# GRU recurrence: both biases as rows of the seed tile, waits moved between two products, setup over four banks and two queues

## The diff under test

Both biases become rows 96 to 127 of `gseed`, picked by extra ones in the one-hot tiles, so that `bias_unit` and the second seed product are gone. `gseed` has its own memory, and VectorE copies the bias rows to all 32 step places. In the step, two groups of waits move ahead of z's products. In the setup, four quarters go through four banks of their own, are split by ScalarE and VectorE, and are sent from SyncE's and GpSimd's queues.

```diff
-        gseed = whh[:].rearrange("p k n -> p (k n)").bitcast(BF16)
+        gseed = sb("gseed", [P, 2 * TC * QW], BF16)
...
-        R, NB, ZB, G = bank[0], bank[1], bank[2], bank[3:5]
+        R, NB, ZB, G = bank[0], bank[1], bank[2], bank[3:8]
...
+                sp.dma_start(brow[:], io["b_rows"]).then_inc(ldb, 16)
...
+                sp.dma_start(gseed[96:P, 0:QW], bpart[:]).then_inc(ldc, 16)
...
-                sp.wait_ge(split_lo, KC)
-                for j in range(AHEAD - 1):
-                    hand_out(j, j % 2, j // KC, j % KC)
+                for j in range(KC):
+                    sp.wait_ge(first_parts, j + 1)
+                    sp.dma_start(gseed[B * j:B * j + B, 0:TC * QW], parts[j][:, 0, :]).then_inc(seeds_first, 16)
...
+                hand_out(KC, 0, 1, 0)
...
-                def bias_unit(into, slot, first):
-                    nc.tensor.matmul(into[:, 0:QW], onesb[:], bias_row[:, bass.ds(slot * QW, QW)], start=first, stop=False)
...
-                def seed_n(at):
-                    seed(NB, 2, pick_in, at)
-                    nc.tensor.matmul(NB[:, 0:P], pick_hn[:].rearrange("p j c -> p (j c)"), bpart[:], start=False, stop=False)
...
                     recur(NB, n_done, 2, [(wlo, h_all, False), (whi, h_all, False)], t)
-                    recur(ZB, z_done, 1, [(whi, h_hi, False), (wlo, h_hi, False), (whi, h_lo_wide, False)], t)
+                    if s == 0:
+                        pe.wait_ge(xc_ready, i + 1)
+                        pe.wait_ge(q_kept, i + AHEAD)
                     if s == QS - 1:
                         pe.wait_ge(seeds_ld[0], (i + KC) // 2 * 48 + 48)
                         pe.wait_ge(seeds_ld[1], (i + KC + 1) // 2 * 48)
+                    recur(ZB, z_done, 1, [(whi, h_hi, False), (wlo, h_hi, False), (whi, h_lo_wide, False)], t)
                     pe.wait_ge(rT_done, t + 1)
                     seed(R, 0, pick, at)
                     pe.wait_ge(nT_done, t + 1)
-                    seed_n(at)
-                    if s == 0:
-                        pe.wait_ge(xc_ready, i + 1)
-                        pe.wait_ge(q_kept, i + AHEAD)
-                        bias_unit(G[0], slot, True)
-                    input_unit(G[0], xc, slot, s, False)
+                    seed(NB, 2, pick_in, at)
+                    input_unit(G[0], xc, slot, s, s == 0)
                     pe.wait_ge(zT_done, t + 1)
                     seed(ZB, 1, pick, at)
...
+                def main(j):
+                    act.wait_ge(unit_done, j * QS + QS)
+                    nc.scalar.copy(parts[j][:, 0, :], G[j][:, 0:QW]).then_inc(first_hi, 1)
+
+                def middle(j):
+                    act.wait_ge(first_rest, j + 1)
+                    nc.scalar.copy(parts[j][:, 1, :], rest0[j % 2][:]).then_inc(first_mid, 1)
...
+                split_state(0)
+                dve.wait_ge(ldc, 16)
+                nc.vector.tensor_copy(gseed[96:P, QW:].rearrange("p (t f) -> p t f", f=QW),
+                                      gseed[96:P, 0:QW].unsqueeze(1).broadcast_to([32, 2 * TC - 1, QW])).then_inc(c_done, 1)
+                split_state(1)
+                rest_of(0)
+                last_of(0)
...
-                for quarter in range(AHEAD - 1):
-                    for a in range(4):
-                        split_gates(quarter, quarter % 2, a, quarter // 2)
+                for j in range(KC):
+                    pool.wait_ge(first_parts, j + 1)
+                    for x in range(1, 3):
+                        at = 32 * x + B * j
+                        nc.gpsimd.dma_start(gseed[at:at + B, 0:TC * QW], parts[j][:, x, :]).then_inc(seeds_more, 16)
...
+                for a in range(4):
+                    split_gates(KC, 0, a, KC // 2)
```

More of the change, by code:

```diff
@@ L724, in gru @@
         rest = sb("gate_rest", [P, QW])
-        parts = [sb(f"parts{i}", [P, 3, QW], BF16) for i in range(2)]
+        parts = [sb(f"parts{i}", [P, 3, QW], BF16) for i in range(KC)]
+        rest0 = [sb(f"gate_rest_first{i}", [P, QW]) for i in range(2)]
         pick = sb("pick", [P, KC, 32], BF16)
         pick_in = sb("pick_in", [P, KC, 32], BF16)
[L728 to L736, removed]
+        brow = sb("brow", [2 * KC, QW])
+        bmid = sb("brow_mid", [2 * KC, QW])
+        bpart = sb("bpart", [2 * KC, 4, QW], BF16)
+        of_bias = sb("of_bias", [P, 2, KC])
+        pick_f = sb("pick_f", [P, KC, B])
         one = sb("pick_one", [P, 32])
@@ L751, in gru @@
             sem("ld"), sem("ldb"), sem("ldc"), sem("c_done"), sem("b_step"), sem("split_hi"), sem("split_lo"))
+        first_hi, first_rest, first_mid, first_parts, seeds_first, seeds_more = (
+            sem("first_hi"), sem("first_rest"), sem("first_mid"), sem("first_parts"), sem("seeds_first"),
+            sem("seeds_more"))
         q_kept, part_step, parts_ready, seeds_ld = (
@@ L778, in _ @@
             def _(sp):
[L779 to L784, removed]
+                sp.dma_start(brow[:], io["b_rows"]).then_inc(ldb, 16)
                 sp.dma_start(cond[:], io["condP"].rearrange("(k p) b -> p k b", p=P)).then_inc(ld, 16)
-                sp.dma_start(brow[:], io["b_hn"]).then_inc(ld, 16)
                 sp.wait_ge(b_step, 6)
[L788 to L791, removed]
+                sp.dma_start(gseed[96:P, 0:QW], bpart[:]).then_inc(ldc, 16)
                 for spent in self.spent:
@@ L800, in hand_out @@
                         sp.dma_start(gseed[at:at + B, bass.ds(par * (TC * QW), TC * QW)], parts[i][:, x, :]).then_inc(seeds_ld[i], 16)
-                sp.wait_ge(split_lo, KC)
-                for j in range(AHEAD - 1):
-                    hand_out(j, j % 2, j // KC, j % KC)
+                for j in range(KC):
+                    sp.wait_ge(first_parts, j + 1)
+                    sp.dma_start(gseed[B * j:B * j + B, 0:TC * QW], parts[j][:, 0, :]).then_inc(seeds_first, 16)
+                sp.wait_ge(seeds_first, 16 * KC)
+                sp.wait_ge(seeds_more, 16 * 2 * KC)
+                for i in range(2):
+                    sp.sem_inc(seeds_ld[i], 48 * KC // 2)
+                hand_out(KC, 0, 1, 0)
                 with sp.Fori(0, NCH // 2) as cc:
@@ L868, in _ @@
                 for quarter in range(AHEAD):
-                    if quarter == 0 or quarter == KC:
+                    if quarter % KC == 0:
                         pe.wait_ge(xc_ready, 1 + quarter // KC)
-                    if quarter >= 2:
-                        pe.wait_ge(q_kept, quarter - 1)
+                    if quarter == len(G):
+                        pe.wait_ge(first_rest, 1)
                     for k in range(QS):
[L874 to L878, removed]
+                        input_unit(G[quarter % len(G)], xc0 if quarter < KC else xc, (quarter - AHEAD) % KC, k, k == 0)
+                pe.wait_ge(c_done, 15)
                 pe.wait_ge(split_lo, KC)
-                for i in range(2):
-                    pe.wait_ge(seeds_ld[i], 48 * KC // 2)
+                pe.wait_ge(seeds_first, 16 * KC)
+                pe.wait_ge(seeds_more, 16 * 2 * KC)
                 seed(R, 0, pick, 0)
-                seed_n(0)
+                seed(NB, 2, pick_in, 0)
                 seed(ZB, 1, pick, 0)
@@ L892, in _ @@
                 for b_ in (R, NB, ZB):
-                    nc.tensor.matmul(b_[:, 0:P], pick_hn[:].rearrange("p j c -> p (j c)"), bpart[:], start=False, stop=True)
+                    nc.tensor.matmul(b_[:, 0:P], pick[:].rearrange("p j c -> p (j c)"), gseed[:, 0:P], start=False, stop=True)
             @block.scalar
@@ L898, in keep_gates, with split_state @@
                     act.wait_ge(unit_done, quarter * QS + QS)
-                    if not isinstance(quarter, int) or quarter:
-                        act.wait_ge(part_step, quarter * 3 - 1)
+                    act.wait_ge(part_step, quarter * 3 - 1)
                     nc.scalar.copy(gq[:], G[i][:, 0:QW]).then_inc(q_kept, 1)
-                act.wait_ge(ld, 32)
-                nc.scalar.activation(warm[:], cond[:, 0, :], ACT.Sigmoid)
[L905 to L909, removed]
+                def split_state(k):
+                    nc.scalar.copy(whi[:, k, :], whh[:, k, :]).then_inc(split_hi, 1)
+                def main(j):
[4 more added lines that the diff above has]
+                    nc.scalar.copy(parts[j][:, 1, :], rest0[j % 2][:]).then_inc(first_mid, 1)
+                act.wait_ge(ld, 16)
+                nc.scalar.activation(warm[:], cond[:, 0, :], ACT.Sigmoid)
+                split_state(0)
+                split_state(1)
+                split_state(2)
+                main(0)
+                middle(0)
+                main(1)
+                middle(1)
+                split_state(3)
+                main(2)
+                middle(2)
+                main(3)
+                middle(3)
+                act.sem_inc(q_kept, KC)
+                keep_gates(KC, KC)
+                keep_gates(KC + 1, 0)
+                act.wait_ge(c_done, 15)
                 with act.Fori(0, NQ) as i:
```

(73 more changed lines are left out.)

## The program it belongs to

```python
def cell(h, x):
    gi = x @ W_ih + b_ih
    gh = h @ W_hh + b_hh
    i_r, i_z, i_n = jnp.split(gi, 3, axis=-1)
    h_r, h_z, h_n = jnp.split(gh, 3, axis=-1)
    r = jax.nn.sigmoid(i_r + h_r)
    z = jax.nn.sigmoid(i_z + h_z)
    n = jnp.tanh(i_n + r * h_n)
    h_new = (1.0 - z) * n + z * h
    return (h_new, h_new)
...
_, hs = jax.lax.scan(cell, initial_state, xs)
```

## Baseline

| | us |
|---|---|
| median of 3 runs | 2413.53 |
| lowest, highest | 2410.09, 2419.91 |
| profiled execution, its own time | 2400.13 |
| profiled execution, span | 2398.4 |
| busy: TensorE products / weight loads | 2056.0 / 1375.7 |
| busy: VectorE / ScalarE / GpSimd | 1364.9 / 791.8 / 857.6 |

### Its profile

The page is one execution under the profiler, slowest core; times in us unless marked ns, Lnnn a source line. Parts: engine busy times, 40 slices in busy tenths (PEclk is TensorE's granted clock), DMA queues, the critical chain, the costliest instruction groups (busy, mean ns, idle before and its releaser), DMA issues. The chain is left out here.

```text
span 2398.4 us, 100564 instructions
## 1 busy us (share of the span) xinstructions
PE 2056.0 (86%) x42291; PEld 1375.7 (57%) x42306; DVE 1364.9 (57%) x3517; ACT 791.8 (33%) x1695; POOL 857.6 (36%) x1109
## 2 busy tenths in 40 slices
PE   3998888899579999999999999666648988889896
PEld 2544444444257777777777777443436565556564
DVE  3455555654646666666666666454535655655553
ACT  1232232232212222222222222111135565555553
POOL 0000000000143323333333333355546766766764
PEclk9899999999789999999999999777679999999998
DMA  6000000001021111111111111222369998999996
GB/s 250 18 1 0 0 0 0 0 0 53 1 36 21 23 25 20 25 24 21 25 23 21 25 22 22 56 47 38 47 173 223 238 237 224 234 239 220 235 224 115
DMA packets 98402, 192.08 MB, mean 80 GB/s; under 512 B 16315, under 2 KB 43987, under 8 KB 98363
## 3 DMA queue, kind: packets, MB, share of 16 engines
q1 hardware_dynamic: 63003, 116.18, 20.3%
q0 software_dynamic: 32960, 71.98, 14.5%
q10 hardware_dynamic: 2400, 3.42, 0.4%
HBM read 127.45 MB, written 43.71 MB: 71 GB/s over the span
## 5 line engine op out<-in xcount | busy, mean ns | idle before, releaser
L843 PE MATMUL bank<-whi,hx 128*8 128x128 bf16 (+1 forms) x20480 | 482.7, 222 | 10.0 <-issue 5.9
L843 PEld LDWEIGHTS bank<-whi,hx 128*8 128x8 bf16 (+1 forms) x20480 | 360.3, 114 | 114.1 <-DVE hx L981 113.5
L843 PE MATMUL bank<-wlo,hx 128*8 128x128 bf16 (+1 forms) x12288 | 308.6, 219 | 0.0
L1471 POOL DMA_INDIRECT out_rows<-y,slot_tok x128 | 238.6, 1864 | 179.3 <-DMA out_rows<-y,slot_tok 73.9
L1516 PE MATMUL bank<-xgT,wgu_hi 128*112 128x256 bf16 (+1 forms) x1536 | 276.7, 282 | 2.2 <-DVE xgT L1640 2.2
L994 POOL COPY xT<-hx 128x32 f32 x256 | 62.3, 243 | 527.2 <-DVE hx L981 527.2
L822 PE MATMUL bank<-w_in,xc 128*128 (+1 forms) x528 | 231.8, 522 | 5.8 <-ACT gq L901 5.8
L1516 PE MATMUL bank<-xgT,wgu_lo 128*112 128x256 bf16 (+1 forms) x768 | 215.1, 280 | 0.0
L843 PEld LDWEIGHTS bank<-wlo,hx 128*8 128x8 bf16 (+1 forms) x12288 | 213.8, 95 | 0.0
L966 DVE STREAM_TRANSPOSE rT<-bank 128x128 f32<-128x128 f32 x256 | 81.2, 317 | 219.6 <-PE bank L843 219.6
L1516 PEld LDWEIGHTS bank<-xgT,wgu_hi 128*112 128x112 bf16 (+1 forms) x1536 | 180.1, 123 | 38.4 <-issue 31.4
(11 more groups left out here) (258 smaller groups left out, 3912.0 us busy)
## 6 DMA issues: line engine op xcount, KB each, us to landing
wgu<-in_w_gate_up SPq DMA_DIRECT2D x64, 704.0 KB, 4.7
whh<-parts SPq DMA_DIRECT2D x207, 96.0 KB
wdn<-in_w_down SPq DMA_DIRECT2D x64, 224.0 KB, 4.3
wdn<-in_w_down SPq DMA_DIRECT2D x64, 128.0 KB, 5.3
hs_rows<-rows SPq DMA_DIRECT2D x16, 288.0 KB
x<-in_x SPq DMA_DIRECT2D x4, 1024.0 KB, 19.3
out_rows<-x SPq DMA_DIRECT2D x16, 256.0 KB
w_in<-in_W_qkv SPq DMA_DIRECT2D x1, 3072.0 KB, 27.1
```

Of the source, the lines that this page charges most:

```text
L843: last = nc.tensor.matmul(into[32 * j:32 * j + rows, 0:P], hk, part[:, k, at:at + P], start=False, stop=(a + 1 == len(passes) and k == KC ...
L1471: nc.gpsimd.indirect_dma_start(self.out, bass.IndirectOffsetOnAxis(slot_tok[:, u:u + 1].bitcast(U32), 0), y[e % 2][h][:], None, compute_op ...
```

## A guess before measuring

In the recurrence only what delays TensorE's restart behind the state's scan was taken to count. Loop 16 us and setup 12 us gave 2413.5 - 28 = 2385.5, stated as 2387 us, range 2372 to 2404.

## On the chip

Run time went down by 1.5%.

The changed kernel takes 2372.76 us (median of 4, 2370.58 to 2378.60), the kernel before 2411.81 us (median of 4, 2398.41 to 2419.91). The ratio is 0.9849 with a 95% interval of 0.9819 to 0.9879, that is 36 us less (29 to 44): faster, by less than 2%. The predicted time was 2387 us, the range 2372 to 2404; the measured time lies 0.8 us above its lower end.

The account below looks back on a forecast made before the run.

Parts of the forecast that it names:

- The loop's size: Recurrence of 256 steps: 64 x 0.25 = 16 us saved, from the first and fourth steps of each quarter; other steps nothing.
- only change place: Fourth step of a quarter, at the loop's turn: the moved waits stay as idle issue elsewhere, so they save nothing.
- z's lateness: Steps with moved waits: z's products come later and pass whole into both steps, 64 x 0.4 us, about 2437 us; slower 0.05.
- The first step: First step of each quarter: TensorE restarts 0.30 us late; fewer products and the moved wait free at most 0.24, counted 0.15 us.
- The fourth step: Fourth step of each quarter: TensorE idles 0.62 us in issue at the loop's turn; only 0.1 us counted as saved.
- Dropping the second seed product: Fourth step of each quarter: its removal counted as 0.1 us saved.
- The setup: Ahead of the loop: four quarters split by two engines, twelve transfers from two queues; loop starts near 675, 12 us saved.
- The copy of the bias rows: Front of the setup: a new VectorE copy of 11,904 bf16 elements, estimated at 5 to 10 us from the memset.

## Review

### Why the prediction was right, and where it was not

**The main cause.** The kernel became faster mostly because TensorE restarts earlier behind the first and the fourth step of every quarter (the restart is the first product with the new state), and it does so mostly because the waits moved. The loop took 824.0 us with everything of the change but the new loop, 808.4 with the waits alone moved, 817.8 with the bias products alone dropped, and 804.4 with both. Moving the waits is worth 13.4 to 15.6 us, dropping the products 4.0 to 6.2 us, the new setup 8 to 9 us.

**The loop's size was right, its parts were not.** The prediction gave the loop 16 us, as 64 times 0.15 us in the first step and 0.1 in the fourth; the traces show 16.8 and 18.0. In the first step it did credit the moved wait, but of the fourth step's waits it held that they "only change place". That step failed. Behind z's products the waits leave TensorE idle for 0.25 us in the fourth step and 0.19 to 0.22 us in the first, just where the seeds (the products that put the next step's input gates into the banks) stand before the restart. Ahead of z's products no idle time appears; the interval behind the third step, in which z comes later, grows from 3.08 to 3.13 us, and that is the whole price visible. Waits that cost 0.2 us in one place cost 0.05 in another.

The trace has the records of TensorE's sequencer too (PEldq), and they show why. First the first step's two waits in the changed kernel, then, with the waits put back and the products gone, the same two waits and the step behind them (count, shortest/median/longest ns, first and last start):

```profile
L842 PEldq ALU_OP  x1: 36/36/36, 1104.0 to 1104.0; - x1
L843 PEldq ALU_OP  x1: 32/32/32, 1104.1 to 1104.1; - x1
```

```profile
L850 PEldq ALU_OP  x1: 32/32/32, 1108.1 to 1108.1; - x1
L851 PEldq ALU_OP  x1: 32/32/32, 1108.2 to 1108.2; - x1
L815 PEldq FUSED_REGOPS  x1: 51/51/51, 1108.3 to 1108.3; - x1
```

In the changed kernel the first of them starts at 1103.98, while the last of n's products, which stands before it in the program, starts at 1104.18: over the 64 quarters the sequencer is 0.19 to 0.52 us ahead of the products there (median 0.21), and its steps run beside work. Put back, the three steps lie 0.09 us apart in a gap of 0.31 us between two weight loads, in which no further product starts. What these two waits are for had been signalled at least 1.5 us before in every quarter, so the price is that of the steps and not of a wait. The Trainium skill, "TensorE: Matmul & The Clock Gate", in its part on the array's architectural detail, gives TensorE a queue of 64 instructions; the rows agree with work done ahead, and do not show the depth.

**z's lateness** (z's products behind the moved waits) was forecast as the strongest way to the other side, 0.4 us per quarter, or 25.6 us in all, which makes 2439 us and not the 2437 that it gave. It is 0.05 to 0.06 us in each of the two steps.

**The first step** was priced at 0.15 us (at most 0.24, less 0.09 for z's lateness) and gave 0.24 (3.32 to 3.08): with the waits back and the products gone it was 3.21, with the products back and the waits ahead 3.14, so the waits give 0.13 to 0.19 us of it, the products 0.06 to 0.12, and neither is enough alone.

**The fourth step** was misread. The prediction took 0.62 us of idle issue as what every fourth step shows. It is the turn of an outer loop and stands behind every sixteenth step; there the change gains nothing (3.5 to 4.0 us before and after). The ordinary fourth step idled 0.25 us for the seed waits, and the interval behind it fell from 3.30 to 3.14 us. Dropping the second seed product, to which the prediction gave 0.1 us here, gives 0.02 at most (3.16 with both products back; with the waits put back 3.30 and 3.32).

So the loop's sum came out partly by luck: 64 times 0.24 us and 48 times 0.16, less 64 times 0.05 for z in the fourth step and some 2 us in the first steps of the loop, make 18 us. The forecast had 9.6 us for the first of these four terms, 6.4 for the second by a product that gives next to nothing, and no term for the last two.

**The setup** was forecast at 12 us and is 8.0 and 9.2 us. The copy of the bias rows was sized well (5 to 10 us forecast, 6.35 measured), and moving it behind the splits took 6.5 us off the setup. What was missing is the last leg: GpSimd's transfers landed 4.6 to 8.3 us after issue, 5.5 in the median, and the loop started 7.8 us after the last of them had been issued. The first steps also pay: the intervals behind the first three were 3.75, 3.36 and 4.36 us, some 2 us above the median (0 and 1 us in the two traces of the kernel before). Why is seen in the trace only as idle issue:

```profile
695.04 0.29 DVE L1011 TENSOR_TENSOR_SCAN hx<-dz,dh 128x64 f32<-128x64 f32 x1 [0.26 <-DVE dh L1007]
...
697.98 0.10 PEld L832 LDWEIGHTS bank<-whi,hx 128*8 128x8 bf16 x2 [1.18 <-issue]
...
699.40 0.29 DVE L1011 TENSOR_TENSOR_SCAN hx<-dz,dh 128x64 f32<-128x64 f32 x1 [0.26 <-DVE dh L1007]
```

This is the fourth step, but its waits for seeds are not the cause: the idle time lies inside z's products, 14 weight loads behind the waits, and the seeds had landed by 693.5. The kernel with the setup alone, which has these waits behind z's products, and one trace of the kernel before idle in the same group of products (1.06 and 0.89 us between starts). Seven of the eight traces show it, and in each it ends 1.25 to 1.47 us after a 16 KB packet of an instruction queue has ended (here 695.78 to 696.72). That points to the loading of code; no run tried it.

**What stays open.** The first medians differ by 39 us and their ratio gives 36 (29 to 44), while setup and loop explain 24.8 us. Run again beside the kernel before, the change gave 28 us (17 to 39), with 27.2 explained. The kernel before against itself gave 0.9986 (0.9960 to 1.0012), so the comparison does not lean; but with the setup alone 16 us (10 to 22) were measured and 6.6 explained. The rest is in stages that no edit touches, and a part of it goes with TensorE's mean granted clock.

In the loop that clock was 1.00 in all eight traces; the experts, the same code, took 631 to 637 us where it was 0.94 or 0.95, and 642 to 649 us where it was 0.91 to 0.93. Over the 48 runs of the kernel before in the later session, a mean clock lower by 0.01 went with some 12 us more. By an estimate from this, the ten runs with the setup alone, at 0.925 against 0.920, owe 6 us to the clock, which leaves 10 against the 6.6 explained; the same sum leaves 30 us for the whole change (27.2 explained), 22.5 for the moved waits with the new setup (22.8) and 14.4 for the dropped products with it (14.2). Why the clock differs from run to run is not shown, and of the first runs of the kernel before only one clock is on record (0.927). So 11 to 14 us of the first measured gain stand in no term of the prediction. Setup and loop alone give 2411.8 - 24.8 = 2387.0 us, the forecast itself; with a setup forecast 4 us too large and a loop that came out partly by luck, that agreement is luck too.

### What to carry to other kernels

A wait against a computed value has a price, here some 0.1 us for each step of the sequencer, and whether it shows depends on what stands in front of it: put it where the engine has work queued and where what follows it has slack, not between the last product and the restart. Read a lateness from all repetitions of a step; the one that the page or a short window shows may be the turn of an outer loop. Compare the granted clock before a difference is looked for in stages that no edit touches. And in a setup, put a copy that nothing waits for until the end behind the work that feeds transfers.

### What the runs showed of the hardware

- Where TensorE's outer loops turn, at 15 of 255 intervals, a step takes 3.5 to 4.0 us instead of 3.13 to 3.32, in all eight traces alike.
- A wait whose value TensorE's sequencer computes takes 0.09 to 0.16 us a step. With products still to run ahead of it the sequencer began such a wait a median 0.21 us before the last of them started, and no idle time showed; behind the last of them the same waits left TensorE idle for 0.19 to 0.25 us.
- GpSimd's 96 KB transfers from one tile to another landed 4.6 to 8.3 us after issue, with twelve issued from two queues within 10 us. The Trainium skill, "DMA: Bandwidth & Descriptors", in its section on the anatomy of a GpSimd transfer, fits one transfer with 2.0 us plus bytes over 436 GB/s; an estimate from it for 96 KB is 2.2 us, and the trace does not agree.
